# Attention scores in 64-row halves of TensorE, with queries and keys laid out through a DRAM scratch

### Which function is being tuned?

```python
x = x + 0.5 * _L0_ffn_ref(_layernorm(x), ...)
x = x + _L0_attn_ref(_layernorm(x), ...)     # 16 heads of 8, causal softmax
x = x + 0.5 * _L0_ffn_ref(_layernorm(x), ...)
x = x + 0.5 * _L1_ffn_ref(_layernorm(x), ...)  # shared and 8 routed experts, top 2
x = x + _L1_attn_ref(_layernorm(x), ...)     # 16 heads, 16 features, value width 64
x = x + 0.5 * _L1_ffn_ref(_layernorm(x), ...)

# _L0_attn_ref
qk = jnp.where(causal, jnp.einsum('bthd,bshd->bhts', qh, kh), -jnp.inf)
attn = jax.nn.softmax(qk, axis=-1)
# _L1_attn_ref: features [1, q/2, q(x)q/(4 sqrt 2)], that is a weight 1 + s + s*s/2 of a score s,
# causal, and the sum with the values is divided by the sum of the weights
```

### Which lines change?

- Queries and keys have a layout in which the three parts of an even head stand in rows 0 to 23 (or 0 to 47) and those of the odd head next to it in rows 64 and up. A score matmul contracts rows 0 to 39 (max), 0 to 40 (exp) or 0 to 47 (sq), or the same rows from 64 on. The padded copies of the keys and their steps on VectorE are gone.
- The layout is made through DRAM: for each of queries and keys three writes of a part (128 KB in stream A, 256 KB in B) and two reads of three parts (192 KB, 384 KB), in place of 24 transfers within SBUF. All units of an attention wait for all of its four reads.
- The causal mask of the maxima, one matmul of 128 columns over 128 rows for each block, is now two matmuls over 64 rows for each unit: 128 and 64 columns wide, twice that where a unit has two blocks on the diagonal.
- Units hold heads of one half alone, and each half has a semaphore of its own. A pair of heads in stream B has six units where it had five, two of them of 256 columns.
- The orders, the filler matmuls (401 before, 290 after) and the L and R strings of all engines are new.

```diff
 def units_of(heads):
     return ([[(0, h)] for h in range(heads)] + [[(1, h), (3, h)] for h in range(heads)]
-            + [[(2, h), (2, h + 1)] for h in range(0, heads, 2)])
+            + [[(2, h) for h in range(j, heads, 2)] for j in range(2)])
...
+def lane_of(unit):
+    (_, head), *_ = unit
+    return head % 2
...
             def qkv0(h, it, _n, step):
-                sp.wait_ge(h.dve, drained(h, it, step, "k"))
-                for g in range(NG):
-                    rows = slice(32 * g, 32 * g + 32)
-                    for dst, parts in ((h.q0a, (h.q0h, h.q0h, h.q0l)), (h.kall, (h.k0h, h.k0l, h.k0h))):
-                        for a, part in enumerate(parts):
-                            sp.dma_start(dst[32 * a:32 * a + 32, g, :], part[rows, :]).then_inc(h.qk0_laid[g], 16)
+                for i, (name, hi, lo) in enumerate((("q", h.q0h, h.q0l), ("k", h.k0h, h.k0l))):
+                    sp.wait_ge(h.hi_ready, it * 2 + i + 1)
+                    for a in HI_PARTS[name]:
+                        sp.dma_start(h.parts[i, a].rearrange("d m s -> m d s"), hi[:, :]).then_inc(h.parts_out[i], 16)
+                    sp.wait_ge(h.dve, drained(h, it, step, name))
+                    sp.dma_start(h.parts[i, LO_PART[name]].rearrange("d m s -> m d s"), lo[:, :])\
+                      .then_inc(h.parts_out[i], 16)
+                for i, dst in enumerate((h.q0a, h.k0a)):
+                    sp.wait_ge(h.parts_out[i], 16 * 3 * (it + 1))
+                    for j in range(2):
+                        src = h.parts[i].rearrange("a d (m j) s -> j (a d) m s", j=2)[j]
+                        sp.dma_start(dst[HALF * j:HALF * j + 3 * HD0, :, :], src).then_inc(h.qk0_laid, 16)
...
-            def pad0(h, it, g, step):
-                passed.wait_ge(h.qk0_laid[g], (it + 1) * 16 * QK_DMAS)
-                dve.memset(h.q0a[OFF_ROW:P, g, :], 0.0)
-                for hd in range(GH * g, GH * g + GH):
-                    last = dve.tensor_scalar(h.kpad0[0:OFF_ROW, hd, :], h.kall[0:OFF_ROW, g, :],
-                                             headmask[0:OFF_ROW, hd % GH:hd % GH + 1], None, ALU.mult)
-                last.then_inc(h.kpad0_ready, 1)
...
             def rowmax(h, it, n, step):
...
-                    mm(ps[:, c0:c0 + n_keys], h.q0a[:, g, qt * P:(qt + 1) * P],
-                       h.kpad0[:, g * GH + j, 0:n_keys], start=True, stop=False)
-                    last = mm(ps[:, c0 + n_keys - P:c0 + n_keys], identb[:, :], negmask[:, :],
-                              start=False, stop=True)
-                last.then_inc(h.filled, 1)
+                    mm(ps[:, c0:c0 + n_keys], h.q0a[rows, pair, qt * P:(qt + 1) * P], h.k0a[rows, pair, 0:n_keys],
+                       start=i == 0, stop=True, skip_group_check=i > 0)
+                rows = slice(half, half + HALF)
+                diagonals = {(0,): (3,), (1, 3): (2, 3), (2, 2): (1, 3)}[tuple(kt for kt, _ in unit)]
+                apart = diagonals[-1] - diagonals[0]
+                for c in range(2):
+                    first, width = c * HALF, P - c * HALF
...
+                    last = mm(out, identab[rows, c, :], neg, start=False, stop=True, skip_group_check=True)
+                last.then_inc(h.filled_in[lane(step)], 1)
...
             def exp(h, it, n, step):
...
                 for kt, j in UNITS0[u]:
-                    c0 = segment(kt, j, GH) - u * S
-                    last = mm(ps[:, c0:c0 + WIDTH[kt]], h.kpad0[:, g * GH + j, kt * P:(kt + 1) * P],
-                              h.q0a[:, g, kt * P:S], start=True, stop=True)
-                last.then_inc(h.filled, 1)
+                    c0, pair = segment(kt, j, GH) - segment(*UNITS0[u][0], GH), (g * GH + j) // 2
+                    last = mm(ps[:, c0:c0 + WIDTH[kt]], h.k0a[rows, pair, kt * P:(kt + 1) * P],
+                              h.q0a[rows, pair, kt * P:S], start=True, stop=True)
+                last.then_inc(h.filled_in[lane(step)], 1)
...
             def sq(h, it, n, step):
                 p, u = divmod(n, NU1)
-                if p < 4 and u == 0:
-                    passed.wait_ge(h.kpad1_ready, it * 4 + p + 1)
+                if n == 0:
+                    passed.wait_ge(h.qk1_laid, (it + 1) * 16 * QK_DMAS)
                 ps = fill(passed, h, it, step, "s")
+                rows, slot = slice(HALF * lane(step), HALF * lane(step) + 3 * FEAT), 2 * (p % 4) + p // 4
                 for kt, j in UNITS1[u]:
...
-                    last = mm(ps[:, c0:c0 + WIDTH[kt]], h.kpad1[:, 2 * p + j, kt * P:(kt + 1) * P],
-                              h.q1a[:, p, kt * P:S], start=True, stop=True)
-                last.then_inc(h.filled, 1)
+                    last = mm(ps[:, c0:c0 + WIDTH[kt]], h.k1a[rows, slot, kt * P:(kt + 1) * P],
+                              h.q1a[rows, slot, kt * P:S], start=True, stop=True)
+                last.then_inc(h.filled_in[lane(step)], 1)
```

More of the change, by code:

```diff
@@ L48 @@
 VC = 32
+HI_PARTS, LO_PART = {"q": (0, 1), "k": (0, 2)}, {"q": 2, "k": 1}
+HALF = 64
 OFF_ROW = 96
+SHIFT_ROW = 40
 OFF_UNIT = 64.0
@@ L78, in segment, with columns_of @@
         return (heads + head) * S + WIDTH[1]
-    return 2 * heads * S + head * WIDTH[2]
+    return 2 * heads * S + head % 2 * (heads // 2 * WIDTH[2]) + head // 2 * WIDTH[2]
 def units_of(heads):
     return ([[(0, h)] for h in range(heads)] + [[(1, h), (3, h)] for h in range(heads)]
-            + [[(2, h), (2, h + 1)] for h in range(0, heads, 2)])
+            + [[(2, h) for h in range(j, heads, 2)] for j in range(2)])
+def lane_of(unit):
+    (_, head), *_ = unit
+    return head % 2
+def columns_of(unit, heads):
+    first = segment(*unit[0], heads)
+    return first, sum(WIDTH[kt] for kt, _ in unit)
 UNITS0, UNITS1 = units_of(GH), units_of(2)
-COLS0, COLS1 = len(UNITS0) * S, len(UNITS1) * S
+COLS0, COLS1 = 5 * GH // 2 * S, 5 * S
 NU0, NU1 = len(UNITS0), len(UNITS1)
 COMPLETE0 = {GH - 1: (0,), 2 * GH - 1: (1, 3), NU0 - 1: (2,)}
-COMPLETE1 = {1: (0,), 3: (1, 3), 4: (2,)}
+COMPLETE1 = {1: (0,), 3: (1, 3), 5: (2,)}
 NC = len(COMPLETE1)
@@ L115 @@
 ORDER_A = listed("""
-    load stat.0 centre.0 norm.0 low.0 up0.0-1 down0.0-1 stat.1 centre.1 norm.1 qkv0 pad0.0 max.0-2 pad0.1 max.3-6
-    pad0.2 max.7-9 pad0.3 shift.0 max.10 max.11 max.12 max.13 exp.0 max.14 exp.1 max.15 exp.2 max.16 exp.3
+    load stat.0 centre.0 norm.0 low.0 up0.0-1 down0.0-1 stat.1 centre.1 norm.1 qkv0 max.0-2 max.3-6
+    max.7-9 shift.0 max.10 max.11 max.12 max.13 exp.0 max.14 exp.1 max.15 exp.2 max.16 exp.3
     max.17 exp.4 max.18 exp.5 max.19 shift.1 exp.6 max.20 exp.7 max.21 exp.8 max.22 exp.9 max.23 exp.10 max.24
@@ L124 @@
 ORDER_B = listed("""
[L125 to L130, removed]
+    take stat.0 centre.0 split.0 router.0 gate.0-1 route.0 expert.0-7 stat.1 centre.1 split.1 qk1 v1.0 sq.0-1
+    v1.1 sq.2-3 v1.2 sq.4-5 v1.3 sq.6-8 den.0 sq.9-11 num.0 sq.12-14 den.1 sq.15-17 num.1 sq.18-20 den.2
+    sq.21-23 num.2 sq.24-26 den.3 recip.0 sq.27-29 num.3 scale.0 sq.30-32 scale.1 den.4 sq.33-35 scale.2 num.4
+    sq.36 scale.3 sq.37-38 den.5 sq.39-41 out1.0 num.5 sq.42-44 den.6 sq.45-47 num.6 den.7 recip.1 num.7
+    scale.4-7 out1.1 stat.2 centre.2 split.2 router.1 gate.2-3 route.1 expert.8-15 store""")
 CUT = ORDER_A.index("max 4")
@@ L183 @@
[L183 to L187, removed]
@@ new lines @@
+            RRLLLLRRRLLRRRLLLLLLRRRLLLRRLLLLRRLLLRRRRLLLRLRRLLLLLLLLLRRRLLLLRLLLRRRLLLRRRRLLLLLRLRRLRRLLLLRRRLLR
+            RLRLLLRLLLRRRRLLLRRRLRRRLLLLRLRLLLRRRRRRLLLLRLRRRRRRRRRLLLRRRLRRLLLLRRRRRRRRRRLLLRRRRRLLRRRRLLLRRRRL
+            LRRLLRRLLLRRRRLLRRRLLLRRRRRRLLLRRRRLLRRLLRRLRRLLLRRRRRLLLRRRRRLLLRRLLRRLLLLLLLRRLLLRLLLLRRLLLRRLLLLL
+            LRRRLLLLLLLLLLRRLLLRRLLLRLLLLLLLLLLLRRRLLLRRRLLLRRLRRRRLLLRLRLRLLLRRRRRRRLLLLRLRRRRRRRRRLLLRRRLRRLLL
+            LRRRRRRRRRRLLLRRRRRLRRRRLLRRRRLRRRRLLLRRRRLLRRRRLLLRRRRRLLLRRRRLRLLLRRRRRLLLRRRRRLLRRRLRRLLLLLLLLLLL
@@ new lines @@
+            LLLLLLLRRRRRLLLRRLLLLRRLLLRRLLLLLLRRRLLLLLLLLLLRRLLLRLLLRRLLLLLLLLLLLRRRLLLRRRLLLRRLRRRRLLLRLRLRLLLR
+            RRRRRRLLLLRLRRRRRRRRRLLLRRRLRRLLLLRRRRRRRRRRLLRLRRRRLLLLRRRRLLLRRRRLRRRRLLLRRRRLLLRRRLLLRRRRRRLLLRRR
+            RLLRRLLRRRRLLRRRRRLLLRRRLLRRLLLRRLLRRLLLLLLLRRLLLRLLLLRRLLLRRLLLLLLRLLLLRRLLLLLLRRLLLRRLLLRLLLLLLLLL
+            LLRRRLLLRRRLLLRRLRRRRLLLRLRLRLLLRRRRRRRLLLLRLRRRRRRRRRLLLRRRLRRLLLLRRRRRRRRRRLLLRRRRRLLRRRLLLRRRRRLL
+            RRLLRRLLLRRRRLLLRRRLLRRRRRLLLRRRRRLLRRLLRRLRRLLLRRRRLLRLLLRRRLLLRRLLLLLLLRRRRRLLLRRLLLLRRLLLRRLLLLLL
@@ new lines @@
+            RRRLLLLLLLLLLRRLLLRRLLLRLLLLLLLLLLLRRRLLLRRRLLLRRLRRRRLLLRLRLRLLLRRRRRRRLLLLRLRRRRRRRRRLLLRRRLRRLLLL
+            RRRRRRRRRRLLLRRRRRLRRRRLLRRRRLRRRRLLLRRRRLLRRRRLLLRRRRRLLLRRRRLLLLRRLLRRRRLLLRRRRRLRLLLRRRRLLLLLLRRL
+            LRRLLLLLLLRRLLLRLLLLRRLLLRRLLLLLLRRRLLLLLLLLLLRRLLLLRLLRRLLLLLLLLLLLRRRLLLRRRLLLRRLRRRRLLLRLRLRLLLRR
+            RRRRRLLLLRLRRRRRRRRRLLLRRRLRRLLLLRRRRRRRRRRLLRLRRRRLRRRRLLRRRRLRRRRLLLRRRRLRRRLLLRRRRRRLLLRRRRLLLRRL
```

(128 more changed lines are left out.)

220 lines of the change are left out of this document (97 added, 123 removed), and 27 rows, old and new, of the table WARM.

### Where does the old version spend its time?

The page is one execution under the profiler, slowest core; times in us unless marked ns, Lnnn a source line. Parts: engine busy times, 40 slices in busy tenths (PEclk is TensorE's granted clock), DMA queues, the critical chain, the costliest instruction groups (busy, mean ns, idle before and its releaser), DMA issues. The chain is left out here.

```text
span 1445.7 us, 28280 instructions
## 1 busy us (share of the span) xinstructions
PE 1288.7 (89%) x10866; PEld 777.4 (54%) x10866; DVE 945.8 (65%) x2923; ACT 724.3 (50%) x1245; POOL 439.5 (30%) x763
## 2 busy tenths in 40 slices
PE   6799888999889997899879998899988998889998
PEld 4554554446644565445654456544565445654456
DVE  6896477347973479734897448864498645874257
ACT  3166435744366444664446543475435753457443
POOL 1024101650026500264013630046300472017730
PEclk9899999999999999999999999999999999999999
DMA  3100001000020000100001000020010100011000
GB/s 121 44 2 2 8 23 37 9 9 14 10 52 2 9 18 13 45 1 9 22 9 45 2 9 23 1 52 2 8 30 1 45 1 1 1 52 45 2 2 16
DMA packets 37207, 28.85 MB, mean 20 GB/s; under 512 B 7960, under 2 KB 36304, under 8 KB 37072
## 3 DMA queue, kind: packets, MB, share of 16 engines
q1 hardware_dynamic: 37072, 27.04, 6.9%
HBM read 5.90 MB, written 2.10 MB: 6 GB/s over the span
## 5 line engine op out<-in xcount | busy, mean ns | idle before, releaser
L1009 DVE TENSOR_REDUCE left<-bank 128x4 f32<-128x512 f32 x280 | 184.6, 683 | 29.8 <-PE bank L1273 28.0
L860 ACT ACTIVATE right<-bank 128x512 f32<-128x512 f32 x280 | 158.5, 596 | 82.8 <-PE bank L1383 73.6
L816 ACT ACTIVATE left<-bank 128x512 f32<-128x512 f32 x280 | 160.3, 598 | 78.4 <-PE bank L1294 76.9
L730 POOL TENSOR_SCALAR_AFFINE_SELECT left<-left 128x512 f32<-128x512 f32 (+1 forms) x144 | 83.0, 591 | 330.1 <-ACT left L816 295.9
L1207 PE MATMUL bank<-right,pairs 128*128 128x512 f16 x588 | 158.0, 391 | 13.6 <-DVE right L1088 6.7
L750 POOL TENSOR_SCALAR right<-right 128x1024 f32<-128x1024 f32 x168 | 152.6, 908 | 14.7
L730 POOL TENSOR_SCALAR_AFFINE_SELECT right<-right 128x256 f32<-128x256 f32 (+1 forms) x240 | 99.4, 426 | 151.5 <-ACT right L860 141.9
L1271 PE MATMUL bank<-left 128*128 128x512 f16 (+1 forms) x448 | 118.2, 312 | 29.5 <-DVE left L1009 21.6
L1109 DVE SCALAR_TENSOR_TENSOR right<-bank,right 128x128 f32<-128x128 f32 x448 | 125.9, 343 | 11.8 <-PE bank L1359 6.8
L1409 PE MATMUL bank<-right 128*32 128x256 f32 (+3 forms) x1792 | 133.1, 435 | 0.0
L1359 PEld LDWEIGHTS bank<-ew,right 128*128 128x128 f32 x896 | 114.1, 191 | 27.7 <-DVE right L1098 13.0
(11 more groups left out here) (276 smaller groups left out, 2244.1 us busy)
## 6 DMA issues: line engine op xcount, KB each, us to landing
right<-right SPq DMA_DIRECT2D x168, 64.0 KB, 2.0
left<-left SPq DMA_DIRECT2D x168, 32.0 KB, 1.8
left<-x_dram SPq DMA_DIRECT2D x7, 256.0 KB, 2.9
out_dram<-right SPq DMA_DIRECT2D x7, 256.0 KB, 2.3
left<-left SPq DMA_DIRECT2D x24, 64.0 KB, 2.0
right<-right SPq DMA_DIRECT2D x24, 32.0 KB, 1.9
wo<-wo_dram SPq DMA_DIRECT2D x1, 512.0 KB, 3.8
ew<-ew_dram SPq DMA_DIRECT2D x1, 512.0 KB, 4.2
```

What stands on the lines that cost most here:

```text
L730: return pool.affine_select(out=v, in_=v, compare_op=ALU.is_ge, fill=fill, base=0, pattern=[[0, heads], [1, P]], channel_multiplier=-1)
L816: act.activation(h.probs[:, g % 2, u * S:(u + 1) * S], ps[:, :], ACT.Exp).then_inc(h.act, 1)
L860: act.activation(h.wts[:, p % 2, u * S:(u + 1) * S], ps[:, :], ACT.Square, bias=1.0, scale=FEAT ** -0.5).then_inc(h.act, 1)
L1009: dve.tensor_reduce(h.bmax[:, u * NT:(u + 1) * NT], ps[:, :].rearrange("p (b k) -> p b k", k=P), AX.X, ALU.max).then_inc(h.dve, 1)
```

### How long did it take before?

| What | Value |
|---|---|
| time, median of 3 runs | 1450.77 us (1449.39 to 1452.67) |
| profiled execution, span | 1445.7 us |
| TensorE busy | 1288.7 us, 89% of the span, 10866 matmuls |
| VectorE busy | 945.8 us, 65% |
| ScalarE busy | 724.3 us, 50% |
| GpSimd busy | 439.5 us, 30% |
| layout transfers within SBUF, 64 KB each (stream B) | 2.0 us from issue to landing |
| DMA, all queues | mean 20 GB/s |

### What was expected?

The prediction took TensorE to bound the kernel, busy 1288.7 of 1445.7 us. It summed 1451 - 36 (overlap) - 15 (VectorE) + 12 (mode changes and DRAM wait) = 1412 us, and predicted 1410 us, range 1345 to 1465.

### Faster or slower?

Run time went up by 5.6%.

The changed kernel takes 1529.88 us (median of 4 runs, 1526.65 to 1537.28) where the one before takes 1450.08 us beside it: 1.056 times as long, with a 95% interval of 1.0527 to 1.0593. The profiled execution has a span of 1524.9 us.

A forecast was written before the change was run, and what follows sets the result against it.

The forecast's parts named there:

- the wait for the layout is mostly covered by the other stream: First score unit waits for a DRAM write then read, each near 2.9 us; with array-mode changes, 12 us counted against.
- the overlap of opposite halves: Score matmuls of exp and sq in opposite halves hide each other's time: 51 us in all, 36 us counted.
- The reasoning on program order: Matmuls overlap only when program-order neighbours use opposite halves: single-matmul units of exp and sq pair fully, max gains nothing.
- The relief of VectorE: VectorE loses 76 us of key copies, so TensorE waits less for its reductions: 15 us counted as gain.
- The way to slower that it named: About 1000 units each change array mode on both sides, idling TensorE: 120 us, ending near 1490 us; slower given 0.19.
- its own other terms: Overlap gain 36 us, VectorE gain 15 us, mode changes and DRAM wait 12 us against: 1451 us becomes 1412 us.

### Why was the prediction wrong?

It forecast 1410 us and faster; the kernel takes 1529.88 us, 5.6% slower.

**The failed step: that the wait for the layout is mostly covered by the other stream, counted at 12 us.** It is the main cause of the measured outcome. All of stream B's scores now wait for all four reads from DRAM, and the new order has both streams lay out queries and keys at the same point, with nothing of the other between. TensorE stands still for 7 to 11 us in each of eight batches, 83.5 us in all, where the same matmuls waited 1.4 us for VectorE's key copies before. In three batches in the middle, the changed kernel takes 556.4 us, of which 33.0 us are these waits, and the kernel before 527.5 us. With B's layout made for the first batch of its two streams only, six waits fewer, the kernel took 1462.38 us, 67 us less. DRAM was not needed for the loss: the old kernel with its transfers within SBUF, made to wait for all 24 and not for the first 6, took 1553.64 us, 101 us more than it had (the wait stood on VectorE there, and TensorE waited for it). The latency of a whole layout is about the same in both, some 17 to 19 us; what DRAM adds by itself was not measured. The prediction compared one write and one read with one transfer, near 2.9 us each; it should have counted the issues on the queue (5.4 us for four reads), a landing of 6.7 us, and above all looked at what the order of the two streams puts on TensorE behind the step. That all units wait for all four reads was known from the change itself.

**A term that was missing: the granted clock.** It is 0.926 of full speed where it was 0.980. The span times the share not granted is 29 us before (1445.7 times 0.020) and 113 us after (1524.9 times 0.074); part of that falls on idle time and costs nothing. Two things lower it. Behind each wait TensorE works for some 12 us at 1.2 GHz; kept busy with fillers in the wait, the six matmuls behind it took 1.47 us and not 2.74 us, though these fillers were too long and that kernel as a whole took 1561.72 us. And score matmuls over 40 to 64 rows go with a lower clock than the same ones over 96 or 128 rows: all scores in one half 1510.87 us and clock 0.938, over the whole array 1461.9 us and 0.972, with the layout once in both. The Trainium skill, page "TensorE: Matmul & The Clock Gate", Part 1, puts the clock down to how busy TensorE has been. The stop and the slow stretch behind it agree with this; the kernels with all scores in one half and over the whole array do not follow from busy time alone, as the one with the lower clock was busier (78.98 of 80 us against 75.35, at 0.68 against 0.99).

**Right in kind: the overlap of opposite halves**, counted at 36 us. Against all scores in one half, opposite halves gained 48.5 us (1510.87 to 1462.38). The clock not granted differs by 22 us between them (94 and 72 us), so at least some 26 us are the overlap itself, an estimate. The reasoning on program order, that single-matmul units pair and max does not, is in line with that size; it was not tested alone. But the half-array form costs about as much in clock and in changes of form as it gains in overlap: 1462.38 us with opposite halves, 1461.9 us with the whole array and no overlap, in the same order of matmuls. So against the whole-array form the halves brought nothing over the whole kernel.

**The relief of VectorE, counted at 15 us, was there but was not a gain.** VectorE's busy time fell by 90 us, and TensorE's waits for it, added up over all its lines, from 103.3 to 85.2 us, 18 us less: close to what was counted. TensorE's waits for ScalarE rose from 26.7 to 42.1 us beside that, 15 us, a term that the sum did not have.

**The way to slower that it named, changes of array form, is real and small here.** It put some 0.06 us on each side of about 1000 score units, 120 us in all, and ended near 1490 us; with its own other terms (1412 + 120) it would have been 1532 us. The measured 1529.88 us is near that by coincidence: with the layout waits taken away it is 1462.38 us, and nearly all changes are still there (536 of 555). In the traces a change costs more than it said, some 0.10 us: a 512-column score matmul is followed 0.22 us later by a matmul over 128 rows when it has 96 rows, and 0.32 us later when it has 48. But there are far fewer, since the order puts units of both streams next to each other: 555 changes of form in the changed kernel against 357 in the one before, 20 us at most for the 198 more. The Trainium skill, page "TensorEngine Tiling (Array Packing)", Key Properties, says that a change of tiling mode drains the engine; this trace agrees, with the 0.10 us.

**What stays open.** With the layout made once, the kernel is still 0.6% slower than the one before, though TensorE has fewer fillers and overlaps its scores. It is not slower in the loop: three batches in the middle took 522.5 us against 527.5 us. The loss is at the start. The fifth batch is loaded at 543.8 us and not at 496.7 us, and the last part makes up for some of it (394.7 us against 421.5 us), but the new order also has more work in the first part (3717 matmuls against 3530), so these two cannot be compared part by part. One full layout wait of 11.2 us lies there, and a granted clock of 0.91 against 0.97; how the rest divides was not measured. A weave with A's softmax between B's layout and its scores was not tried either. Moving three steps of B's values into the wait gained only 10.6 us (1519.32 us), since A's layout stands behind B's in the queue and TensorE then waited 28 us for that.

### What carries over to other kernels?

Before a layout step is made coarser, look at when its first consumer starts and what stands between on the engine that bounds: a chain of transfers that takes as long as before costs nothing when its first quarter is enough, and 10 us a batch when all of it is waited for. If two streams share one queue and one point of waiting, filling the first wait can bring the second forward. A gain in TensorE's matmul count or overlap is to be read together with the granted clock, before and after. A loss or gain per batch is best read in a stretch of the loop, as the start and the end can hide it: here the kernel without the layout waits is 5 us faster over three batches of the loop and 10 us slower as a whole.

### What did the runs show of the hardware that was not expected?

- Score matmuls that contract 40 to 64 rows went with a lower granted clock than the same ones over 96 or 128 rows, at equal count, columns and order: 0.68 against 0.99 from 70 to 150 us, 0.938 against 0.972 over the span. The time differed by 49 us, of which at most 16 us are changes of array form.
- A change between half-array and whole-array matmuls costs some 0.10 us in either direction (0.32 us from start to start behind 512 columns, against 0.22 us), as much as a change to 32 columns does (0.31 us).
- Two matmuls of 512 columns in opposite halves take 0.22 us together, the time of one.
- The return to 2.4 GHz behind a stop of 10 to 11 us took about 12 us of work with half-array scores, and under 7 us in the old kernel with whole-array ones (six matmuls in 2.29 us at 636.4, in 1.46 us at 640.8).
- Four reads from DRAM, each of 384 KB into 48 rows, took 5.4 us to issue and 6.7 us to land, 12 us for both.
